# Group 3's activations turned by VectorE and carried through memory, in a quantised gated cross-attention and feed-forward kernel

### What does this kernel compute?

```python
x = x + tanh(g_xattn) * channel_attention(layernorm(x), ctx)   # x: 8 x 512 x 512
def qlinear(a, w, b):
    sa = max(abs(a).max(), 1e-6) / 127
    sw = max(abs(w).max(), 1e-6) / 127
    return (round(a / sa) @ round(w / sw).T + b) * (sw * sa)
h = gelu(qlinear(layernorm(x), w1, b1))     # w1: 2048 x 512
x = x + tanh(g_ffn) * qlinear(h, w2, b2)    # w2: 512 x 2048; its scale needs the maximum of all of h
```

### What was edited?

Group 3 joins the groups whose rows VectorE turns. VectorE, not GpSimd, rounds them, as it did before, but at the start of group 1's maxima and not of group 2's; it turns them at once. TensorE's 16 transposes inside group 2 and the two copies out of PSUM go. The write of the turned rows is issued after group 1's spills and the fetch after the first spill of group 2.

```diff
-        CARRIED = SLOTS + 1
+        CARRIED = SLOTS
@@ SyncE's queue
-                    if c == 0 and g > 2:
+                    if c == 0 and g > 1:
                         fetch_rows(g + 1)
-                if g >= 2:
+                if g >= 1:
                     write_rows(g + 2)
@@ GpSimd
-                n = g - CARRIED
+                n = g - CARRIED - 1
...
-            for g in range(CARRIED, B):
+            for g in range(CARRIED + 1, B):
                 round_rows(g)
@@ VectorE, turn_x
-                dve.wait_ge(rounded_g, g - CARRIED + 1)
+                if g == CARRIED:
+                    dve.wait_ge(xq_done, 4 * g)
+                else:
+                    dve.wait_ge(rounded_g, g - CARRIED)
@@ VectorE, group
-                if g == 2:
-                    quantise_x(g + 1, (s + 1) % SLOTS, turn + (s + 1) // SLOTS)
+                if g == 1:
+                    quantise_x(CARRIED, CARRIED % SLOTS, CARRIED // SLOTS)
+                    turn_x(CARRIED)
                 group_max(g, s, 0)
                 group_max(g, s, 1)
                 if g == 0:
                     evacuate(2, 2)
-                if g == 2:
-                    evacuate(g + 1, (s + 1) % SLOTS)
                 if 2 <= g < B - 2:
                     turn_x(g + 2)
```

### What does the profiler show before the change?

One profiled execution on the slowest core, in us unless ns is written; L12 is line 12 of the kernel. 1 busy time (PEld: TensorE's weight loads), 2 busy tenths in 40 slices (PEclk: granted clock), 3 DMA queues, 4 the chain that ended last, 5 costly groups with the idle time before them and its releaser, 6 DMA issues.

```text
span 358.7 us, 6514 instructions
## 1 busy us (share of the span) xinstructions
PE 345.3 (96%) x2339; PEld 236.3 (66%) x2339; DVE 318.9 (89%) x609; ACT 289.4 (81%) x498; POOL 151.0 (42%) x173
## 2 busy tenths in 40 slices
PE   8989999999999899999999999999999999999995
PEld 2656887887877684454434444444558888888884
DVE  3598999999999979999996966988779999999996
ACT  1567889889898967888789988989799999999520
POOL 2657697797799950079727438340000000000000
PEclk9899999999999999999999999999999999999999
DMA  7999999754311464767779992300483999995126
GB/s 222 375 389 405 405 357 362 239 206 143 120 69 50 164 208 175 290 280 291 324 292 348 350 387 60 117 0 2 142 356 119 352 418 426 425 422 231 75 117 235
DMA packets 25987, 89.22 MB, mean 249 GB/s; under 512 B 2466, under 2 KB 14242, under 8 KB 17507
## 3 DMA queue, kind: packets, MB, share of 16 engines
q1 hardware_dynamic: 25296, 88.35, 64.2%
q10 hardware_dynamic: 658, 0.46, 0.5%
HBM read 57.35 MB, written 31.46 MB: 248 GB/s over the span
## 4 chain that ended last, share of the span: by engine, by line
PE 51%; DVE 18%; ACT 18%; POOL 7%; issue 6%; DVEq 0%; ACTq 0%; POOLq 0%
PE PS L1657 20%; PE PS L1612 15%; DVE hmax L1169 6%; ACT ring L824 5%; PE PS L1610 4%; ACT ring L727 4%; ACT ring L718 3%; PE PS L1386 3%; PE PS L1451 3%; PE PS L1376 3%; DVE hmax L959 2%; ACT ring L677 2%; DVE ring L1138 2%; DVE X L998 1%; ACT w1q L818 1%
## 5 line engine op out<-in xcount | busy, mean ns | idle before, releaser
L804 ACT ACTIVATE ring<-PS,bias,sc 128x512 f32<-128x512 f32 x128 | 98.8, 778 | 16.9 <-PE PS L1610 4.5
L1169 DVE TENSOR_REDUCE hmax<-ring 128x1 f32<-128x2048 f32 x30 | 66.5, 2270 | 2.8 <-ACT ring L804 2.8
L824 ACT ACTIVATE ring<-ring,sc 128x2048 int16<-128x2048 f32 x29 | 55.6, 1987 | 0.0
L1612 PE MATMUL PS<-mid,w1q 128*128 128x512 bf16 x256 | 55.4, 379 | 0.0
L1610 PE MATMUL PS<-mid,w1q 128*128 128x512 bf16 x244 | 53.7, 379 | 0.5 <-DVE mid L1156 0.5
L1612 PEld LDWEIGHTS PS<-mid,w1q 128*128 128x128 bf16 x256 | 25.0, 98 | 30.2
L1610 PEld LDWEIGHTS PS<-mid,w1q 128*128 128x128 bf16 x244 | 23.6, 98 | 28.8 <-ACT ring L804 0.9
L1657 PE MATMUL PS<-w2q,ring 128*128 128x256 f16 x336 | 39.0, 273 | 0.0
L1657 PEld LDWEIGHTS PS<-w2q,ring 128*128 128x128 f16 x336 | 32.9, 98 | 4.0
L1299 DVE SCALAR_TENSOR_TENSOR X<-PS,sc,X 128x512 f32<-128x512 f32 x48 | 35.3, 745 | 0.0
L1465 PEld LDWEIGHTS PS<-w2q,ring 128*128 128x128 f32 x256 | 29.8, 192 | 6.3 <-issue 6.3
(11 more groups left out here) (158 smaller groups left out, 632.5 us busy)
## 6 DMA issues: line engine op xcount, KB each, us to landing
spilled_hidden<-ring SPq DMA_DIRECT2D x20, 1024.0 KB, 4.5
ring<-spilled_hidden SPq DMA_DIRECT2D x20, 1024.0 KB, 8.8
ring<-in_ctxT SPq DMA_DIRECT2D x8, 1024.0 KB, 6.3
ring<-in_ctx SPq DMA_DIRECT2D x8, 896.0 KB, 8.2
X<-in_x SPq DMA_DIRECT2D x7, 1024.0 KB, 9.5
out<-X SPq DMA_DIRECT2D x7, 1024.0 KB, 8.9
ring<-in_w1T SPq DMA_DIRECT2D x4, 1024.0 KB, 12.6
ring<-in_w2T SPq DMA_DIRECT2D x8, 512.0 KB, 3.7
```

The lines of the kernel that those rows point to most:

```text
L804: nc.scalar.activation(ring[:, s * CH + c, (h % CH) * N:(h % CH + 1) * N], PS[:, hidden_bank(s, h), :], ACT.Gelu, scale=SC1, bias=bias1[:, ...
L824: nc.scalar.activation(ring16[:, s * CH + c, 0:CW], ring[:, s * CH + c, :], ACT.Copy, scale=ISH).then_inc(hy_done, n)
L1169: V.tensor_reduce(hmax[:, bass.ds(CH * g + c, 1)], ring[:, s * CH + c, :], AX.X, ALU.max, apply_absolute_value=True).then_inc(hm_done, 1)
L1612: mm = nc.tensor.matmul(hidden.rearrange("p (i t w) -> p i t w", i=NT, t=NT), w, turned_block(g, k), start=(k == 0), stop=(k == NH - 1))
```

### How long did it take before?

| what | value |
|---|---|
| median of 3 runs | 360.6 us (360.44 to 361.57) |
| profiled execution, its span | 360.5 us, 358.7 us |
| busy in the span: TensorE, VectorE, ScalarE, GpSimd | 345.3, 318.9, 289.4, 151.0 us |
| mean granted TensorE clock | 0.994 of full speed |
| cast that ends group 3's quantising, VectorE L1142 | 174.93, 1.07 us |
| four maxima, VectorE L1169, from 183.90 | 8.82 us |
| first write of turned rows, L401: issued | 184.00 us |
| the four fetches of group 4, L409: issued | 187.27 to 189.67 us |
| the four fetches of group 5, L409: issued | 202.42 to 204.19 us |
| writes L401, issue to landing: least, median, most | 2.6, 3.3, 4.4 us |
| fetches L409, issue to landing: least, median, most | 2.5, 2.9, 3.9 us |
| matmuls of group 3, then of groups 4 to 7, on the chain that ended last | 14.06, then 55.27 us |

### What did the forecast say?

The prediction took the hidden stage to be bound by TensorE; -1.8 us up to group 3 and +3.9 us of new waits at groups 4 to 7 moved the rest by about 2.1 us, to 362.7 us, range 361.0 to 364.0.

### Did it help?

Slower: a run takes 1.6% more time than it did.

The change makes the kernel slower: 366.33 us median (365.77 to 367.98) against 360.52 us before, ratio 1.0165 with a 95% interval of 1.0142 to 1.0188. The forecast of 362.7 us had the direction; the loss, 5.8 us, is far beyond the 2.1 us that it gave, and outside its range.

A forecast was written before the change was run, and what follows sets the result against it.

The forecast's parts named there:

- the 2.1 us that it gave: Whole kernel: the rest moves by about 2.1 us, as TensorE loses its gain waiting for rows of groups 4 and 5.
- quantising costs 2.2 + 1.1 us: VectorE ahead of group 1's maxima: with 2.4 us of turning, it moves their end from 172.6 to near 178.2 us.
- the sum: TensorE's path: -1.8 us up to group 3, +3.9 us of new waits at groups 4 to 7.
- The loop: VectorE's maxima, GpSimd's rounding and VectorE's turning: 14.05 us a group against TensorE's 13.8, so VectorE can't catch up.
- the turning of group 4 at 4.1 us late: VectorE: turning of group 4 starts near 185.5 us, when GpSimd's rounding ends, not at 181.50.
- rows of group 5 that land 2.4 us behind the old start: Turned rows of group 5, 1.7 us ahead of their matmuls before, shift by 4.1 us and land 2.4 us behind.
- 1.8 us for the transposes: TensorE before group 3: removing the transposes, with cast wait, PSUM copy and edges, saves some 1.8 us.
- The way to the other side: GpSimd and transfers of groups 4 and 5 run quicker, TensorE keeps 1.8 us: 358.8 us; faster by over 0.3%: chance 0.12.
- Group 3 was to start near 179.3 us: TensorE: without the transposes, group 3's matmuls could start near 179.3 us in place of 181.13.

### Why was the prediction right in direction and wrong in size?

**The main cause.** Moved ahead of group 1's maxima, VectorE's quantising of group 3 runs beside GpSimd's rounding of w2, which lasts to 169.0 us. Its four operations take 6.77 us there instead of 2.20, and this lateness goes to every later group through a loop: VectorE's maxima release GpSimd's rounding of a later group, that releases VectorE's turning of it, and the turning stands ahead of the next maxima. So the rows come late to TensorE. With GpSimd's work held until the quantising was over, and nothing else altered, the four took 1.92 us and the kernel 361.99 us instead of 366.33: 4.3 of the 5.8 us. The prediction's step "quantising costs 2.2 + 1.1 us" was the term that failed: it was 6.77 + 0.69 us, 4.2 us more.

**Where the wrong size came from.** The 2.2 us were read from a place where GpSimd was doing something else. The trace of before showed the collision in small: there the four took 2.20 us against 1.92 us where GpSimd was idle, and GpSimd's four short operations beside them 4.48 us against 3.02 us later. It also showed GpSimd busy with w2 from 154.08 to 169.84 us, over the whole stretch to which the work was to move. Neither was put into the sum. The rows of the kernel before, VectorE first:

```profile
150.68 1.92 DVE L1138 TENSOR_SCALAR ring<-X,small 128x512 int16<-128x512 f32 x4
...
154.08 1.97 POOL L621 TENSOR_SCALAR ring<-ring,sc 128x2048 f32<-128x2048 f32 x1 [20.06 <-DVE sc L1188]
...
167.94 1.90 POOL L623 TENSOR_SCALAR w2q<-ring 128x2048 f16<-128x2048 f32 x1
172.91 4.48 POOL L634 TENSOR_SCALAR ring<-X,small 128x512 f32<-128x512 f32 x4 [3.07 <-DVE hmax L1169]
```

The Trainium skill ("SBUF — State Buffer", section "Who interferes with whom") says that casts and tensor-scalar operations of VectorE can enter modes that need the port pair shared with GpSimd, and that "Whoever issues first gets the shared pair for the whole instruction". The trace agrees with the quoted sentence: VectorE's first operation began 0.01 us after a GpSimd one and ended 0.28 us after it. The same section of the Trainium skill says that on trn2 VectorE's reductions never contend. The trace agrees: two maxima took 4.47 us beside GpSimd's w2 work, and four took 8.82 us later.

**The loop was right.** The prediction said that VectorE can't catch up, since the loop takes 14.05 us a group and TensorE 13.8 us. After the change the turnings follow one another by 14.08 us (189.05 to 203.13), each after a wait for GpSimd. With two of group 1's maxima cut to a sixteenth, 4.0 us of VectorE's work (six maxima took 9.21 us and not 13.21), the time fell by 3.5 us, although quantising stayed slow.

**The rest of the sum was near, in part by luck.** It put the turning of group 4 at 4.1 us late. To compare traces whose stages before differ by up to a microsecond, its start is counted here from the start of the first 20 hidden matmuls that the timeline of group 0 shows in one piece (at 138.40 us before, 137.36 after, then 138.33, 138.31, 138.37 and 137.90 in the order of the table):

| kernel | median us | turning of group 4 starts | later than before |
|---|---|---|---|
| before | 360.5 | 43.10 | |
| after | 366.3 | 51.69 | 8.6 |
| GpSimd's w2 work held back | 362.0 | 46.86 | 3.8 |
| two maxima cut short | 362.8 | 47.67 | 4.6 |
| both | 358.6 | 43.33 | 0.2 |
| early quantising alone, nothing more carried | 366.7 | 49.17 | 6.1 |

Without the blocking, the lateness is 3.8 us (forecast 4.1) and the loss 1.5 us (forecast 2.1). Those 1.5 us are what the earlier place costs without the blocking, but not all of them came by the forecast way: in the profiled execution of that kernel, the slowest of its five (362.79 us), up to 1.7 us came from a fall of TensorE's clock after its 2.68 us wait, for which the sum had no term. Its other runs took 361.40 us and up; how much of their loss is the clock's was not measured, so that 1.5 came near 2.1 is partly luck. The sum also had a slip: rows of group 5 that land 2.4 us behind the old start move the rest by 2.4 us and not by 2.1.

**The gain was there, and was overwritten.** The prediction credited TensorE with 1.8 us for the transposes. With GpSimd's w2 work held back and the two maxima cut short, no group from 3 on waits for its rows, and the kernel takes 358.56 us, 1.95 us under the one before. In the changed kernel that time goes into waits of 3.26, 2.75 and 0.19 us. The way to the other side that the prediction named (the rows in time, 358.8 us) did not happen by itself; its outcome, reached there because VectorE was on time, is what that run with both edits shows.

**A step that missed without cost.** Group 3 was to start near 179.3 us; it started at 181.53 after a wait of 3.26 us, since its rows too came late (written only at 173.09 us, behind the slow quantising). With GpSimd's w2 work held back it started at 179.07 us without a wait. In the changed kernel this did not set the end: with the two maxima cut short group 3 still waited 2.90 us and the time fell all the same.

### What carries over to other kernels?

A duration holds for the neighbours under which it was measured: before work is moved on VectorE, look at what GpSimd does in the new stretch, and take the price from a row with such a neighbour. An engine that idles in every turn (VectorE here 2.8 us of 14.05) has no slack if that idle time is a wait in a loop whose period is that of the stage or longer; work put ahead of the loop's release delays every later turn (here 10.0 us of work, and the turnings 8.6 us later). And a place on the critical path that is shortened by some 2 us is worth that only if the new supplier of its operand comes as early.

### What did the runs show of the hardware?

Three of VectorE's four operations were each held for about as long as one GpSimd instruction: an operation of 0.54 us took 2.17 us beside GpSimd operations of 1.9 to 2.1 us, while GpSimd's own grew only from 1.98 to 2.13 us.

TensorE's clock fell after some of the new waits. Stretches of the trace after (busy time and its instructions, granted clock, DMA share, GB/s):

```profile
178.30:181.50 3.20, 0.00 (x0) 1.00 0.96 307
181.50:183.50 2.00, 1.97 (x5) 0.52 0.98 414
183.50:184.50 1.00, 1.00 (x4) 0.50 1.04 434
...
187.00:188.00 1.00, 1.00 (x7) 1.00 0.57 238
```

After the idle 3.2 us the granted clock was 0.50, the lower level of 1.2 GHz, and group 3 took 15.66 us instead of 13.97. In this kernel that cost nothing, as group 4's rows came later still. The same view just after a wait in three other kernels: GpSimd's w2 work held back (2.68 us of waiting), the early quantising alone (5.28 us), the two maxima cut short (2.90 us).

```profile
195.70:197.00 1.30, 1.27 (x4) 0.50 1.01 429
...
184.90:187.00 2.10, 2.02 (x5) 0.50 0.00 0
...
182.10:184.10 2.00, 1.98 (x10) 1.00 1.02 430
```

In the first of them the fall lay on the chain: the last four groups took 57.01 us there against 55.27 in the kernel before, so up to 1.7 us of what was left of the loss in that execution. In the second, group 3 took 15.79 us against 14.06, again on the chain. In the third the matmuls ran at the full clock, 2.4 GHz, as they did in the changed kernel after its wait of 2.75 us (13.97 us for group 4). So not every wait of this length had that price; each kernel's clock is read from one execution.
